# A graph and expert layer on one core: routing tables with the tile index innermost in 16 bits, pad tables on VectorE, four bias buffers, the right half weighed on VectorE, matmuls ahead of the first tile

### Which function is being tuned?

```python
def _L0_ffn_ref(x, gate_W, gate_b, expert_W, expert_b):          # x: 1250 x 1024
    scores = jnp.maximum((x @ gate_W + gate_b) / TEMP, EPS)      # 8 experts
    p = jax.nn.softmax(scores, axis=-1)
    _, topk_idx = jax.lax.top_k(p, K)                            # K = 2
    topk_mask = jax.nn.one_hot(topk_idx, E, dtype=p.dtype).sum(-2) > 0
    w = jnp.maximum(p, W_THRES)
    w = w / jnp.take_along_axis(w, topk_idx, axis=-1).sum(-1, keepdims=True)
    comb = jnp.where(topk_mask, w, jnp.zeros_like(w))
    y = jnp.einsum('bsd,edf->bsef', x, expert_W) + expert_b      # 8 x 1024 x 1024
    return jnp.einsum('bsef,bse->bsf', y, comb) / K

xn = _layernorm(x, axis=-1)
x = x + _L0_gnn_ref(xn, ...) + _L0_mix_ref(xn[None], ...)[0]
x = x + _L0_ffn_ref(_layernorm(x, axis=-1)[None], ...)[0]
```

### What was edited?

The one-hot tables keep the tile index innermost, all operands of their VectorE instructions are 16-bit and contiguous or broadcast over the outer axis, and two index tables for that (`io_mid`, `io_slot`) are made by GpSimd during the last graph tiles. The products read these tables with a stride. The pad tables are built by three VectorE instructions instead of sixteen GpSimd ones. TensorE reads six block bounds from memory ahead of the token products instead of nine, and the rest behind them. Biases have four buffers. In a block ScalarE weighs the left half only and VectorE the right half; in the last expert's blocks each weighs ahead of its next split. TensorE runs 28 products of `ones` ahead of the first tile. The diff, cut to its core:

```diff
+        p_h16 = gate("p_h16", [P, 2, NT], f16)
+        tokv16 = gate("tokv16", [P, NT], f16)
+        io_mid = at("io_mid", EX, [P, P, NT], f16)
+        io_slot = at("io_slot", EX + P * NT // 2, [P, NSLOT, 2 * NT], f16)
+        assert P * NT // 2 + NSLOT * NT <= D
         YB = G
-        tok_r = gate("tok_r", [P, 2 * NT, P], f16)
-        tok_c = gate("tok_c", [P, 2 * NT, NSLOT], f16)
-        tok_s = gate("tok_s", [P, 2 * NT, NSLOT], bf16)
-        tok_w = gate("tok_w", [P, 2 * NT, 3, NSLOT], bf16)
+        tok_r = gate("tok_r", [P, 2, P, NT], f16)
+        tok_c = gate("tok_c", [P, NSLOT, 2 * NT], f16)
+        tok_s = gate("tok_s", [P, NSLOT, 2 * NT], bf16)
+        tok_w = gate("tok_w", [P, 3, NSLOT, 2 * NT], bf16)
         w_part = gate("w_part", [P, 3, 2 * NT], bf16)
         w_rest = gate("w_rest", [P, 2 * NT])
         yb = at("yb", YB, [P, D])
+        bias = [at(f"bias{b}", word, [P, D]) for b, word in enumerate((EX + 4 * D, EX + 5 * D, YB + D, RAW + 3 * NT * NE))]
...
+            sp.wait_ge(s_wslot, 1)
+            for e in range(2, NBIAS):
+                load_bias(e)
             for e in range(NE - 1):
-                if e >= 1:
+                if 1 <= e and e + NBIAS - 1 < NE:
                     sp.wait_ge(s_ye, first_block[e] * 2 + 2)
-                    load_bias(e + 1)
+                    load_bias(e + NBIAS - 1)
...
+                if t == NT:
+                    nc.gpsimd.iota(io_mid[:, :, :], [[1, P], [0, NT]], base=0, channel_multiplier=0,
+                                   allow_small_or_imprecise_dtypes=True).then_inc(s_iom, 1)
+                    nc.gpsimd.iota(io_slot[:, :, :], [[1, NSLOT], [0, 2 * NT]], base=0, channel_multiplier=0,
+                                   allow_small_or_imprecise_dtypes=True).then_inc(s_tri2, 1)
+                    pool.wait_ge(s_iom, 1)
+                    nc.gpsimd.tensor_scalar(io_mid[:, :, :], io_mid[:, :, :], -MID, None, ALU.add).then_inc(s_tri2, 1)
...
-            step(G.tensor_tensor(pad_t[:, :], pad_ok[:, :], tokv[:, 0:1].to_broadcast([P, NE]), ALU.mult))
-            for e in range(NE):
-                G.tensor_scalar(pad_r[:, e, :], io16[:, :], pad_at[:, e:e + 1], None, ALU.is_equal)
-                last = G.tensor_scalar(pad_c[:, e, :], io16[:, 0:NSLOT], last_b[:, e:e + 1], pad_t[:, e:e + 1], ALU.is_equal, ALU.mult)
-            last.then_inc(s_pad, 1)
+            G.tensor_tensor(pad_t[:, :], pad_ok[:, :], tokv[:, 0:1].to_broadcast([P, NE]), ALU.mult).then_inc(s_padt, 1)
...
+                def left_weighed(i):
+                    act.wait_ge(s_sc[0], i * 16 + 16)
+                    act.wait_ge(s_ye, i * 2 + 3)
+                    act.sem_inc(s_passed, 1)
+                    nc.scalar.activation(y[:, 0:HALF], yb[:, 0:HALF], ACT.Copy, scale=w_slot[:, bass.ds(i, 1)]).then_inc(s_y[0], 1)
                 with act.Fori(first_block[e], first_block[e + 1]) as i:
+                    if e == NE - 1:
+                        left_weighed(i)
                     for h in range(NH):
-                        c = slice(h * HALF, (h + 1) * HALF)
                         act.wait_ge(s_mm, i * 3 + (2 + h))
                         block_hi(i + 1, h)
-                        act.wait_ge(s_sc[h], i * 16 + 16)
-                        act.wait_ge(s_ye, i * 2 + (3 + h))
-                        act.sem_inc(s_passed, 1)
-                        nc.scalar.activation(y[:, c], yb[:, c], ACT.Copy, scale=w_slot[:, bass.ds(i, 1)]).then_inc(s_sum2, 1)
+                        if h == 0 and e < NE - 1:
+                            left_weighed(i)
...
+            def over_slots(v):
+                return v.unsqueeze(1).to_broadcast([P, NSLOT, 2 * NT])
             def token_rows(c):
-                return V.tensor_tensor(tok_r[:, c * NT:(c + 1) * NT, :], io_mid[:, :].unsqueeze(1).to_broadcast([P, NT, P]),
-                                       p_lo[:, c, :].unsqueeze(2).to_broadcast([P, NT, P]), ALU.is_equal)
+                return V.tensor_tensor(tok_r[:, c, :, :], io_mid[:, :, :], p_lo[:, c, :].unsqueeze(1).to_broadcast([P, P, NT]), ALU.is_equal)
             token_rows(0)
-            link(V.tensor_tensor(tok_s[:, :, :], io16[:, 0:NSLOT].unsqueeze(1).to_broadcast([P, 2 * NT, NSLOT]),
-                                 p_hi[:, :, :].rearrange("p c t -> p (c t)").unsqueeze(2).to_broadcast([P, 2 * NT, NSLOT]), ALU.is_equal))
+            link(V.tensor_tensor(tok_s[:, :, :], io_slot[:, :, :], over_slots(p_h16[:, :, :].rearrange("p c t -> p (c t)")), ALU.is_equal))
             for c in range(2):
-                last = V.tensor_tensor(tok_c[:, c * NT:(c + 1) * NT, :], tok_s[:, c * NT:(c + 1) * NT, :],
-                                       tokv[:, :].unsqueeze(2).to_broadcast([P, NT, NSLOT]), ALU.mult)
+                last = V.tensor_tensor(tok_c[:, :, c * NT:(c + 1) * NT], tok_s[:, :, c * NT:(c + 1) * NT],
+                                       tokv16[:, :].unsqueeze(1).to_broadcast([P, NSLOT, NT]), ALU.mult)
             last.then_inc(s_toks, 1)
             token_rows(1).then_inc(s_toks, 1)
...
-                last = V.tensor_tensor(tok_w[:, :, j, :], tok_s[:, :, :],
-                                       w_part[:, j, :].unsqueeze(2).to_broadcast([P, 2 * NT, NSLOT]), ALU.mult)
+                last = V.tensor_tensor(tok_w[:, j, :, :], tok_s[:, :, :], over_slots(w_part[:, j, :]), ALU.mult)
             last.then_inc(s_wtab, 1)
+            dve.wait_ge(s_padt, 1)
+            V.tensor_tensor(last_c[:, :, :], io16[:, 0:NSLOT].unsqueeze(1).to_broadcast([P, NE, NSLOT]),
+                            last_b[:, :].unsqueeze(2).to_broadcast([P, NE, NSLOT]), ALU.is_equal)
+            link(V.tensor_tensor(pad_r[:, :, :], io16[:, :].unsqueeze(1).to_broadcast([P, NE, P]),
+                                 pad_at[:, :].unsqueeze(2).to_broadcast([P, NE, P]), ALU.is_equal))
+            V.tensor_tensor(pad_c[:, :, :], last_c[:, :, :], pad_t[:, :].unsqueeze(2).to_broadcast([P, NE, NSLOT]), ALU.mult).then_inc(s_pad, 1)
...
+                def right_weighed(i):
+                    c = slice(HALF, D)
+                    dve.wait_ge(s_sc[1], i * 16 + 16)
+                    dve.wait_ge(s_ye, i * 2 + 4)
+                    V.tensor_scalar(y[:, c], yb[:, c], w_slot[:, bass.ds(i, 1)], None, ALU.mult).then_inc(s_y[1], 1)
                 with dve.Fori(first_block[e], first_block[e + 1]) as i:
                     for h in range(NH):
                         c = slice(h * HALF, (h + 1) * HALF)
-                        dve.wait_ge(s_sum2, i * 2 + (1 + h))
+                        dve.wait_ge(s_y[h], i + 1)
                         dve.wait_ge(s_mm, i * 3 + (1 + 2 * h))
-                        V.tensor_tensor(yb[:, c], ps[:, h, :], bias[:, e % 2, c], ALU.add).then_inc(s_ye, 1)
+                        V.tensor_tensor(yb[:, c], ps[:, h, :], bias[e % NBIAS][:, c], ALU.add).then_inc(s_ye, 1)
+                        if h == 1 and e == NE - 1:
+                            right_weighed(i)
                         block_lo(i + 1, h)
+                        if h == 1 and e < NE - 1:
+                            right_weighed(i)
...
+            pe.wait_ge(s_const, 1)
+            for _ in range(28):
+                nc.tensor.matmul(ps[:, 7, 0:P], ones[:, :], ones[:, :], start=True, stop=True)
...
-            first_block = [pe.value_load(bounds[0:1, e:e + 1], min_val=0, max_val=NBLK) for e in range(NE + 1)]
+            first_block = [pe.value_load(bounds[0:1, e:e + 1], min_val=0, max_val=NBLK) for e in range(6)]
             for c in range(2):
                 pe.wait_ge(s_toks, c + 1)
                 for t in range(NT):
-                    last = nc.tensor.matmul(ps[:, 2, 0:NSLOT], tok_r[:, c * NT + t, :], tok_c[:, c * NT + t, :],
+                    last = nc.tensor.matmul(ps[:, 2, 0:NSLOT], tok_r[:, c, :, t], tok_c[:, :, c * NT + t],
                                             start=(t + c == 0), stop=(t == NT - 1 and c == 1))
...
+            for e in range(6, NE + 1):
+                first_block.append(pe.value_load(bounds[0:1, e:e + 1], min_val=0, max_val=NBLK))
...
-            for c in range(2 * NT):
-                last = nc.tensor.matmul(ps[:, 7, 0:3 * NSLOT], tok_r[:, c, :], tok_w[:, c, :, :].rearrange("p a b -> p (a b)"),
-                                        start=(c == 0), stop=(c == 2 * NT - 1))
+            for c in range(2):
+                for t in range(NT):
+                    last = nc.tensor.matmul(ps[:, 7, 0:3 * NSLOT], tok_r[:, c, :, t],
+                                            tok_w[:, :, :, c * NT + t].rearrange("p a b -> p (a b)"),
+                                            start=(c + t == 0), stop=(c == 1 and t == NT - 1))
```

More of the change, by code:

```diff
@@ L192, in gps_layer @@
         y = at("y", EX + 3 * D, [P, D])
-        bias = at("bias", EX + 4 * D, [P, 2, D])
+        NBIAS = 4
         assert EX + 6 * D <= RAW
@@ L237, in gps_layer @@
         io16 = gate("io16", [P, P], f16)
-        io_mid = gate("io_mid", [P, P], f16)
```

(50 more changed lines are left out.)

### Where does the old version spend its time?

How to read it: one execution, slowest core, us unless ns; L and a number is a source line. 1 busy time by engine, 2 the same in 40 slices (tenths; PEclk the granted TensorE clock), 3 DMA queues, 4 the chain that set the end, 5 groups by cost and what they waited for, 6 DMA issues and landing times.

```text
span 1249.0 us, 16313 instructions
## 1 busy us (share of the span) xinstructions
PE 1182.7 (95%) x5799; PEld 992.4 (79%) x5799; DVE 734.5 (59%) x1483; ACT 325.5 (26%) x438; POOL 456.7 (37%) x447
## 2 busy tenths in 40 slices
PE   6999999999999999999999999999946999999996
PEld 5788888878788889889977878888845788777874
DVE  7979522454334677777677447997475722543434
ACT  2411212232111111111012213333242521533333
POOL 3960677878685000000000006324126344334343
PEclk9999999999999999999999999999967999999998
DMA  5101442843321322212045651253256955785855
GB/s 206 35 34 34 119 120 69 272 130 86 92 52 29 88 89 89 93 60 61 23 138 182 202 155 49 105 199 111 98 195 193 365 117 86 204 263 93 242 89 131
DMA packets 91031, 156.08 MB, mean 125 GB/s; under 512 B 14786, under 2 KB 45244, under 8 KB 90836
## 3 DMA queue, kind: packets, MB, share of 16 engines
q1 hardware_dynamic: 75556, 129.76, 30.8%
q0 software_dynamic: 15408, 25.44, 11.7%
HBM read 112.95 MB, written 42.04 MB: 124 GB/s over the span
## 4 chain that ended last, share of the span: by engine, by line
PE 83%; DVE 6%; POOL 6%; DMA 2%; issue 2%; ACT 1%; DVEq 0%; ACTq 0%; POOLq 0%; SPq 0%
PE ps L1583 25%; PE ps L1584 25%; PE ps L1585 25%; POOL in L668 4%; DVE e_lo L1427 2%; PE ps L1711 2%; PE ps L1754 2%; PE ps L1823 1%; PE ps L1670 1%; DMA e_raw<-in_L_ffn_expert_W 1%; DMA q_in<-in_L_mix_w_query_right 1%; PE ps L1623 1%; ACT e_hi L949 1%; POOL pad_c L759 1%; POOL pad_r L758 1%
## 5 line engine op out<-in xcount | busy, mean ns | idle before, releaser
L683 POOL DMA_INDIRECT tab_d<-val_i,addr_i x160 | 206.0, 1287 | 109.5 <-issue 109.5
L1583 PE MATMUL ps<-e_hi,lt_hi 128*128 128x512 f32 x368 | 149.0, 405 | 7.9 <-DVE e_lo L1427 6.2
L698 POOL TENSOR_TENSOR att_part<-att 128x640 f32<-128x640 f32 x10 | 15.8, 1577 | 365.9 <-PE ps L1585 352.6
L1585 PE MATMUL ps<-e_hi,lt_lo 128*128 128x512 f32 x368 | 144.3, 392 | 0.0
L1584 PE MATMUL ps<-e_lo,lt_hi 128*128 128x512 f32 x368 | 144.1, 392 | 0.0
L1583 PE MATMUL ps<-xt_hi,q_hi 128*128 128x416 f32 (+1 forms) x384 | 142.9, 372 | 0.0
L1584 PE MATMUL ps<-xt_lo,q_hi 128*128 128x416 f32 (+1 forms) x384 | 136.1, 354 | 0.0
L1585 PE MATMUL ps<-xt_hi,q_lo 128*128 128x416 f32 (+1 forms) x384 | 135.5, 353 | 0.0
L1260 DVE TENSOR_TENSOR cnt<-ps,cnt 128x256 f32 x208 | 87.5, 421 | 40.7 <-PE ps L1711 25.5
L784 POOL DMA_INDIRECT out<-y,row_put x46 | 73.6, 1600 | 91.2 <-ACT y L991 72.6
L1583 PEld LDWEIGHTS ps<-e_hi,lt_hi 128*128 128x128 f32 x368 | 69.5, 189 | 30.9 <-DVE e_lo L1427 14.1
(11 more groups left out here) (288 smaller groups left out, 2673.6 us busy)
## 6 DMA issues: line engine op xcount, KB each, us to landing
e_raw<-in_L_ffn_expert_W SPq DMA_DIRECT2D x64, 512.0 KB, 8.4
acc<-in_x SPq DMA_DIRECT2D x18, 512.0 KB, 8.3
w_raw<-in_L_mix_w_key SPq DMA_DIRECT2D x16, 512.0 KB, 3.7
h_d<-hs SPq DMA_DIRECT2D x18, 256.0 KB, 2.0
q_in<-q_d SPq DMA_DIRECT2D x9, 512.0 KB, 5.2
xm<-in_x SPq DMA_DIRECT2D x18, 256.0 KB
h_in<-h_d SPq DMA_DIRECT2D x9, 512.0 KB, 5.8
mix_d<-xm SPq DMA_DIRECT2D x18, 256.0 KB
```

The source lines that it names most:

```text
L683: nc.gpsimd.indirect_dma_start(out=tab_d, out_offset=bass.IndirectOffsetOnAxis(ap=addr_i[0:EP, j:j + 1], axis=0), in_=val_i[0:EP, j:j + 1] ...
L1583: nc.tensor.matmul(o, lh, rh, start=(k == 0), stop=False)
L1585: return nc.tensor.matmul(o, ll, rh, start=False, stop=(k == last_k))
```

### How long did it take before?

| what | value |
|---|---|
| median of 3 runs | 1251.67 us (1250.13 to 1252.03) |
| profiled execution: its own time, its span | 1250.8 us, 1249.0 us |
| TensorE busy | 1182.7 us (95%) |
| VectorE, ScalarE, GpSimd busy | 734.5, 325.5, 456.7 us |
| chain of waits, by engine | PE 83%, DVE 6%, POOL 6%, DMA 2%, issue 2%, ACT 1% |
| 880 to 910 us: TensorE busy, granted clock | 10.0 of 10.0 us in each 10 us, 1.00 |
| 920 to 950 us: TensorE busy, granted clock | 1.02, 4.08, 1.14 of 10.0 us, 0.50 |
| mean DMA rate, 970 to 1000 us | 393, 353, 397 GB/s in each 10 us |

### What happened to the run time?

The edit saved 0.64% of the run time.

The changed kernel takes 1245.23 us, the median of 19 runs (1239.89 to 1251.20); the kernel before, timed beside it, takes 1252.19 us (19 runs). The ratio is 0.9936, with a 95% interval of 0.9922 to 0.9949, so the change is worth about 8.0 us (6.4 to 9.8). The profiled execution took 1245.23 us with a span of 1243.4 us.

The account below looks back on a forecast made before the run. Between the graph stage and first expert block, TensorE was taken as bound by tables, not its own work. 1251.7 - 8.9 - 1.5 - 2.8 - 0.8 + 2 gave about 1239.5 us; predicted 1239 us, 1233 to 1246 in 8 of 10 cases.

Parts of the forecast that it names:

- The wait of 8.9 us for the pad tables goes: Ahead of block 0, three VectorE instructions have the pad tables ready before the weight products end, saving TensorE's wait: 8.9 us.
- The low splits of expert 0: At the first block, these splits run beside block 0 and are not expected to hold it for long.
- The token products come 1.5 us sooner: Before the first block, six bound loads instead of nine and faster 16-bit tables bring the token products about 1.5 us earlier.
- the strided reads: In the products that read the new tables, strided reads may give back some of the 1.5 us; no size given.
- Earlier splits at the start of an expert, 2.8 us: At seven expert boundaries, with the right half weighed on VectorE, splits start perhaps 0.4 us earlier: 2.8 us.
- The end, 0.8 us: At the kernel's end, with its scatter, the change gains 0.8 us.
- The products ahead of the first tile give nothing: At the kernel's start, these products give nothing, as the chain there runs over VectorE and GpSimd.
- The weight loads give back 2 us: At the first experts, weight loads, 12.37 us for one on the chain, cannot all move as far: 2 us lost.
- The feared way to a slower kernel: In all 23 blocks, VectorE weighing delays bias adds or splits, costing 16 us, ending near 1255 us; slower: 0.04.

### Why was the prediction right in direction and too large in size?

The forecast was 1239 us, 12 to 13 us faster, with a range of 1233 to 1246 us. Measured was 1245.23 us at a ratio of 0.9936, about 8 us faster: inside the range, near its slow end. The terms sum to 1239.7 us, not to the 1239.5 us that the prediction gives, which changes nothing. The main cause of the gain is that the pad tables left GpSimd. There they took from 935.0 to 949.5 us, with TensorE waiting 8.86 us for them ahead of the first block; on VectorE they are three instructions of 2.0 us in sum. With this part alone the kernel took 0.9956 of the time before, and with this part alone undone it was at 0.9999.

- **The wait of 8.9 us for the pad tables goes.** Right: with this part alone the first product came 9.6 us sooner behind the gate scores (22.00 instead of 31.59 us). The low splits of expert 0, which now run beside block 0, did not hold it up either: TensorE was busy for 10.0 of 10.0 us from 940 to 950 us and from 950 to 960 us.
- **The token products come 1.5 us sooner, by fewer loads of bounds and faster tables.** Right for the products, wrong for what follows. The first table fell from 1.51 to 0.84 us. VectorE: DVE Perf Modes, in the Trainium skill, says in "Mode 2×_1P" that 16-bit operands with step 1 run at two results a cycle; the trace agrees, with 1.8 times the speed. The token indices came 1.4 us sooner (12.19 instead of 13.62 us behind the gate scores). By the profile TensorE waits 5.29 us for VectorE's tables in front of these products now; before, the 7.18 us there had nothing of another engine at their end. But the same layout makes TensorE read its operands with a stride, and the 20 weight products took 3.40 us instead of 1.68 us at the same granted clock of 0.50, the token products 1.37 instead of 0.89 us. The weight products start 1.3 us sooner behind the gate scores than with the pad tables alone moved (19.0 instead of 20.3 us) and take 1.7 us longer, so the first block starts 0.45 us later than with the old layout. The forecast let the strided reads give back "some" of the gain; they gave back all. SBUF — State Buffer, in the Trainium skill, says in "Door 1: The DMA port swizzle" that accesses which cross to a new line of 16 bytes each time pay a penalty. The steps here are 20 and 40 bytes, and the slower products agree with that; no run tried a step below 16 bytes.
- **Earlier splits at the start of an expert, 2.8 us.** Right for the wait, and more: TensorE's wait for the low splits fell from 6.2 to 2.1 us. At the start of the last expert the low splits began 1.7 us instead of 2.5 us behind the bias add of the right half, since ScalarE no longer weighs that half (0.72 us) ahead of its high splits. With full loads the time did not follow, as the last term shows.
- **The end, 0.8 us.** Too large: from the last bias add to the end of the span it went from 11.4 to 11.2 us.
- **The products ahead of the first tile give nothing.** Right: without them the kernel took 0.9943 (0.9915 to 0.9971) of the time before, against 0.9936 with them.
- **The weight loads give back 2 us.** The mechanism was right, but this is the term that failed, by its size. With the weight loads of experts 2 to 7 halved, the stage from the gate scores to the last bias add went from 317.7 us before the change to 303.5 us after it, a gain of 14.2 us. The other terms that lie in this stage (8.9, 1.5 and 2.8) sum to 13.2 us; the gain is made up otherwise, of 9.5 us up to the first product, where 10.4 us were forecast, and 4.7 us behind it. With full loads the stage went from 319.3 to 311.2 us, a gain of 8.1 us. The loads gave back 6.1 us, three times the forecast. The times say the same less sharply: halving the loads took about 8.4 us from the changed kernel and 2.9 us from the kernel before, 5.5 us apart. About 4 of the 6.1 us are plain waiting, as TensorE's wait for bias adds rose from 1.6 to 5.7 us and is nothing in both with halved loads. Most of the rest is the granted clock, which fell to 0.50 for 3.4 us behind a wait of 2.6 us for a bias add near 986 us; products took 0.43 us there instead of 0.23 us, which costs an estimated 1.6 us.

The loads gave back more because the blocks came sooner and the loads hardly did. Experts 0 and 1 have one block each, so the weights of expert 2 are soon wanted, and DMA moved 340 to 398 GB/s in each 10 us from 960 to 990 us, at a share of 1.04 to 1.05. The first load of expert 2 was issued 33.5 us behind the gate scores before and 32.4 us after (951.8 and 953.4 us), while the first product moved from 31.6 to 22.5 us. In the changed kernel this load did not wait for VectorE: the split that frees its buffer began at 947.41 us and took 1.22 us. SyncE issued the last load of expert 1 at 946.98 us and then nothing until the first of two bias rows at 952.56 us; by its program it reads the nine block bounds there. Its timeline in the changed kernel, 946 to 956 us:

```profile
945.84 1.46 SPq L607 DMA_DIRECT2D e_raw<-in_L_ffn_expert_W  x2
952.56 0.81 SPq L610 DMA_DIRECT2D bias<-in_L_ffn_expert_b  x2
953.41 2.26 SPq L607 DMA_DIRECT2D e_raw<-in_L_ffn_expert_W  x4
```

From 951 to 953 us DMA was nearly still, with a share of 0.07 and 24 GB/s. The same gap of 5.6 us stood in the kernel before (946.19 to 951.77 us), where the buffer came free only as it ended, and in the kernel with the pad tables alone moved (945.82 to 951.42 us), which has no bias rows there. What it would give to issue these loads sooner was not tried.

The early start of the blocks is not the whole story, though. With the pad tables put back on GpSimd the first product came at 29.6 us, and TensorE still waited 5.4 us for bias adds, against 1.6 us before. Which part of the rest of the change brings that, the faster splits, the weighing on VectorE or the two bias rows ahead of the loads, was not tried.

The 2.7 us by which the profiled execution is later at the gate scores lie within what both codes show. Kernels whose code up to there is that of before reached them at 918.2, 918.3, 923.6 and 925.3 us, and kernels with the changed code, one of them without the products ahead of the first tile, at 917.8, 917.8, 920.5 and 921.0 us.

The feared way to a slower kernel, the weighing on VectorE delaying bias adds in all 23 blocks, did not come: with the weight loads halved TensorE waited for no bias add, with the weighing in place. It takes 0.5 to 0.8 us a block on VectorE and stands behind the block's bias adds.

### What carries over to other kernels?

Look for a short piece of bookkeeping on a slow engine that stands in front of a long TensorE stage: sixteen small GpSimd instructions kept TensorE waiting for 9 us here, and three VectorE ones took them off the path. Before counting the whole wait as gain, ask whether the transfers that feed the next stage move with it; if they are issued behind work that did not move, the wait turns up again there, and halving the transfers in a trial kernel shows how much. A layout that suits one engine's writer can cost as much at another engine's reader.

### What did the runs show of the hardware?

VectorE's instructions ran longer while GpSimd made the new index tables. The timelines after, GpSimd and VectorE from 897 to 910 us:

```profile
899.16 4.20 POOL L724 IOTA io_mid<- 128x1280 f16 x1
...
904.63 3.47 POOL L729 TENSOR_SCALAR io_mid<-io_mid 128x1280 f16<-128x1280 f16 x1
```

```profile
900.00 3.90 DVE L1438 TENSOR_SCALAR xn<-x_in,mv,nt 128x1024 f32<-128x1024 f32 x1
...
905.49 2.71 DVE L1411 SCALAR_TENSOR_TENSOR hp<-hneg,hp 98x512 f32<-98x512 f32 x1 [1.33 <-ACT hp L932]
```

The same two VectorE instructions took 0.81 and 0.69 us before; each ends close to the end of the GpSimd instruction beside it. Two more profiles of kernels with these index tables show the same, 3.9 and 2.71 us. What it costs on the path cannot be told: from the transposes that follow the last graph product to the gate scores it took 11.4 to 13.9 us in four kernels with the code of before, and 11.8 to 13.8 us in four with the changed code.

In the same stretch early in the kernel, 62 to 66 us, the granted clock was 1.00 in two kernels with the code of before and 0.50 in two others with that code, and 0.50 in the four with the changed code, one of them without the products ahead of the first tile. TensorE had a wait of 1.4 us for VectorE near there both in the kernel before, at 1.00, and in the one without these products, at 0.50. What decides whether the clock falls was not tried.
